# Row-tiled groups of row maxima in the last attention layer, and scores parted around the values

## The chip, the cores and the metric

The kernel runs on all 8 cores of one Trainium2 chip; each core computes one image of the batch. The metric is the device time in microseconds of the slowest core, as a median of runs.

## The reference

`x` is (8, 256, 32, 32): eight images of 256 channels and 1024 tokens. Four attention layers follow each other. Layers 0 to 2 (group norm and single-head attention twice, then an attention with narrow queries and keys) are not touched. The last one is touched:

```
tokens = x.reshape(B, C, N).transpose(0, 2, 1)
qkv = (tokens @ w_proj + b_proj).reshape(B, N, 8, 96);  q, k, v = split(qkv, 3, axis=-1)
attn = softmax(einsum('bihd,bjhd->bijh', q, k) * SCALE, axis=2)
res = einsum('bijh,bjhd->bihd', attn, v).reshape(B, N, 256)
out = res @ w_out + b_out + tokens
```

It has 8 heads of 32 channels, and the softmax runs over the keys j.

## The kernel before, in words

Every engine has its own program, written out in order, and the engines meet only at semaphores. PSUM is one tensor `banks` of 8 banks, each 128 x 512 float32.

**Blocks and steps.** The last layer is cut in 4 blocks (`BLK`): head group g (heads 0 to 3 or 4 to 7) times query chunk ch (512 queries). A block has 8 steps, one for each tile of 128 keys, so there are 32 steps (`STEPS3`). Block n is steps 8n to 8n+7.

**One step on TensorE.** `score3(s, hd)` (L770) makes the scores of 128 keys by 512 queries of one head in one bank. Its operands are stacks of 96 rows, which hold the high and low parts of q and k so that one pass gives nearly full precision, and a 97th row that subtracts each query's maximum. ScalarE's `exp3(s)` (L1036) turns the four banks into `probs3`, one activation a head. `weigh3(s-1)` (L781) multiplies the step before by the values: four matmuls with 32 output columns each, side by side in the array (the trace counts 8 records). In some steps `denominators` (L788) adds up sums of `probs3`, in steps 4, 6, ..., 22, 26 and 30.

**The maxima.** Each query's maximum must be known a block ahead. The maxima of block 0 come from `first_maxima` (L720 on TensorE, L1394 on VectorE), before the steps: four matmuls with 32 rows each, from different rows of the high parts alone, and one VectorE reduction over two banks. Those of blocks 1 to 3 are made by `row_max3(c)`, c = 0 to 95: one matmul of 96 rows (L743) for one head, one tile of 128 queries and one half of the keys, then one VectorE reduction over one bank (L1381). They use banks 5, 6 and 7 in turn. `maxima_by(s)` spreads them: 4 ahead of step 0, 5 in each of steps 0 to 11, 4 in each of steps 12 to 19. When a block's maxima are whole, `join_halves` joins them, `turn_max3` turns them (L750), ScalarE's `copy_rows` copies them (L1019) and SyncE places them by DMA as the 97th row (L414); this stood in step 8n+5, and the first score of the next block waits for it.

**The ring.** Scores use banks 0, 1 and 2 in turn (four banks once the maxima are done). A score waits until the exp that last read its bank has ended; `ring_before` works that out.

Of the kernel before, what the change touches and what calls it, by code (L numbers as in the profile page):

```python
# [21 lines left out]
ALU = mybir.AluOpType  # L22
ACT = mybir.ActivationFunctionType
AX_X = mybir.AxisListType.X
# [12 lines left out]
D = 32  # L37
# [11 lines left out]
STEPS3 = BLK * NT  # L49
RING3 = 3  # L50
PB3 = 5
PAIRS = HG * TCH
SINGLES = NCH * PAIRS
STEP_MAX = SINGLES // NT
LEAD = 4
MAX_FIRST = 4
PV_BANK, DEN_BANK, MAX_BANK = 3, 4, 5
MAX_BANKS = 3
SUM_AT = 4
# [6 lines left out]
HEADS_AT = (6, 6, 5)  # L66
ROWS_AT = 5

# [21 lines left out]
def build(nc, x, consts, small_dram, w_gn, w2, w3, out):  # L90
    ctx = ExitStack()
    with ctx:
# [127 lines left out]
        def tile(t):  # L220
            return slice(t * P, (t + 1) * P)
# [31 lines left out]
        def last_parts(l, ch, mt):  # L253
# [7 lines left out]
                 ("v", 0, 2), ("v", 0, 3), ("k", 1, 0), ("q", 1, 0), ("k", 1, 1), ("q", 1, 1)]  # L261
        UNIT_BANKS = (0, 1, 0, 1, 0, 1, 0, 1, 0, 1, 7, 4)
        BESIDE = 2
# [15 lines left out]
        def qk_before(n):  # L279

            return sum(kind != "v" for kind, _, _ in UNITS[:n])
# [16 lines left out]
        for _s in range(STEPS3):  # L298
            if _s % NT == ROWS_AT + 1 and _s // NT + 1 < BLK:
                RING.append(("rows", _s // NT + 1, 0))  # L300
            RING += [("score", _s, hd) for hd in range(HG)]

        def ring(*use):
# [6 lines left out]

        def maxima_before(s):

            return min(MAX_FIRST + (STEP_MAX + 1) * s, STEP_MAX * (s + LEAD), (BLK - 1) * SINGLES)

        def maxima_by(s):

            return range(maxima_before(s), maxima_before(s + 1))


        WIDE_FROM = min(s for s in range(STEPS3) if maxima_before(s) == (BLK - 1) * SINGLES) + 1  # L320
        four_from = RING.index(("score", WIDE_FROM, 0))
        RING_BANK = [n % RING3 if n < four_from else (MAX_BANK, 0, 1, 2)[(n - four_from) % 4] for n in range(len(RING))]

        def max_bank_number(c):
            return MAX_BANK + c % MAX_BANKS

        def max_bank(c):
            return banks[:, max_bank_number(c), :]

        def row_bank(n):  # L330
# [3 lines left out]
        def proj_bank(t):  # L334

            return banks[:, MAX_BANK + 1 + t, :]

# [94 lines left out]
        def _(pe):  # L432
# [290 lines left out]

            def row_max3(c):

                n, m = 1 + c // SINGLES, c % SINGLES
                hd, t, half = m // (NCH * TCH), m // NCH % TCH, m % NCH
                g, ch = n // NCH, n % NCH
                by_pool = STACKS[POOL_STACK] == ("q", g, (ch,))
                if m == (POOL_HEADS * NCH * TCH if by_pool else 0):  # L730
                    pe.wait_ge(*stack_of("q", g, ch))
                if m == 0:
                    if by_pool:
                        pe.wait_ge(pool_stacked, 3 * POOL_HEADS * DMA)
                    for key_chunk in range(NCH):
                        pe.wait_ge(*stack_of("k", g, key_chunk))
                if c == 0:
                    pe.wait_ge(first_done, 2 * NCH * TCH)
                if max_bank_number(c) == UNIT_BANKS[len(UNITS) - 2] and c < MAX_BANKS:
                    pe.wait_ge(unit_full, qk_before(len(UNITS) - 1))  # L740
                if c >= MAX_BANKS:
                    pe.wait_ge(max3_done, c - MAX_BANKS + 1)
                mm(max_bank(c), stacks[g][0][0:ST, ch, hd, tile(t)], stacks[g][1][0:ST, half, hd, :], start=True, stop=True).then_inc(max3_made, 1)  # L743

# [7 lines left out]
            def score3(s, hd):  # L752
                n = s // NT
                g, ch, jt = n // NCH, n % NCH, s % NT
                if jt == 0 and hd == 0:
                    if n == 0:
                        pe.wait_ge(unit_full, qk_before(len(UNITS) - 2))
                        pe.wait_ge(first_done, 2 * NCH * TCH)
                        pe.wait_ge(*stack_of("q", 0, 0))
                        for key_chunk in range(NCH):  # L760
                            pe.wait_ge(*stack_of("k", 0, key_chunk))
                    pe.wait_ge(ones_placed, g + 1)
                    pe.wait_ge(rows_placed[n], DMA)
                use, dst = ring("score", s, hd)
                before = ring_before(use)
                if before:
                    pe.wait_ge(ring3_free, before)
                if use == four_from:
                    pe.wait_ge(max3_done, (BLK - 1) * SINGLES)
                mm(dst, stacks[g][1][0:ST + 1, jt // TCH, hd, tile(jt % TCH)], stacks[g][0][0:ST + 1, ch, hd, :], start=True, stop=True).then_inc(ring3_full, 1)  # L770
# [35 lines left out]
            def project(ch, t, groups):  # L806

                last = groups[-1] * NCH + ch
                if last < BLK - 1:
                    pe.wait_ge(proj_lo, last + 2)  # L810
                else:
                    pe.wait_ge(heads_div, BLK)
                if ch:
                    pe.wait_ge(out_done, t + 1)
                elif t == 0:
                    pe.wait_ge(max3_done, (BLK - 1) * SINGLES)
                for group in groups:
                    if group * NCH + ch < BLK - 1:
                        ins = mm3(proj_bank(t), halves(out_w_both, full, group, tile(t)), halves(heads_both, full, group, chunk(ch)), group == 0, group == NG - 1)
                    else:  # L820
                        ins = mm(proj_bank(t), out_w[:, group, tile(t)], heads[:, group, chunk(ch)], start=group == 0, stop=group == NG - 1)
                if groups[-1] == NG - 1:
                    ins.then_inc(proj_made, 1)
# [19 lines left out]
            for n in range(3 + TCH, len(UNITS) - LATE):  # L843
                convolve3(n)
            turn_max3(0)
            for n in range(len(UNITS) - LATE, len(UNITS)):
                convolve3(n)
            for c in range(maxima_before(0)):
                row_max3(c)
            for s in range(STEPS3):  # L850
                n, jt = s // NT, s % NT
                maxima = list(maxima_by(s))
                for hd in range(HG):
                    score3(s, hd)
                    for c in maxima[hd:hd + 1]:
                        row_max3(c)
                for c in maxima[HG:]:
                    row_max3(c)
                if s:
                    weigh3(s - 1)  # L860
                for g in sums_at(s):
                    denominators(g)
                if jt == ROWS_AT and n + 1 < BLK:
                    turn_max3(n + 1)
            project(0, 0, range(NG))
# [12 lines left out]
        def _(act):  # L878
# [181 lines left out]
            for s in range(STEPS3):  # L1060
                n, jt = s // NT, s % NT
                exp3(s)
                if s == OUT_W_AT:
                    act.wait_ge(out_w_loaded, DMA)
                    run(out_w_both[0][:, :, :], out_w[:, :, :], ACT.Copy).then_inc(proj_hi, 1)
                if n and jt == HEADS_AT[n - 1]:
                    round_heads(n - 1)
                if jt == 0 and n:
                    copy_heads(n - 1)
                if jt == ROWS_AT and n + 1 < BLK:  # L1070
                    copy_rows(n + 1)

# [96 lines left out]
        def _(dve):  # L1169
# [207 lines left out]

            def row_max3(c):
                n, m = 1 + c // SINGLES, c % SINGLES
                dve.wait_ge(max3_made, c + 1)  # L1380
                nc.vector.tensor_reduce(half_max[:, n % 2, m // NCH, m % NCH:m % NCH + 1], max_bank(c), AX_X, ALU.max).then_inc(max3_done, 1)  # L1381
                if m == SINGLES - 1:
                    dve.wait_ge(max3_done, c + 1)
                    join_halves(n)
# [75 lines left out]
            join_halves(0)  # L1460
            for c in range(maxima_before(0)):
                row_max3(c)
            for s in range(STEPS3):
                n, jt = s // NT, s % NT
                maxima = list(maxima_by(s))
                if s % 4 == 0 and s // 4 - 1 in QUADS:
# [4 lines left out]
                if s == STEPS3 - 1:  # L1471
                    add_to_last_pair(STEPS3 - 2)
                for c in maxima[0:2]:
                    row_max3(c)
                if n == BLK - 1 and jt == DIVIDE_AT:
                    for part in range(DIVIDE_PARTS - 1):
                        invert_denominators(n - 1, part)
                elif 0 < n < BLK - 1 and 0 <= jt - DIVIDE_AT < DIVIDE_PARTS - 1:
                    invert_denominators(n - 1, jt - DIVIDE_AT)
                for c in maxima[2:]:  # L1480
                    row_max3(c)
            add_projection(0, 0)
# [57 lines left out]
```

## Time and profile before

| what | value |
|---|---|
| median of 3 runs | 346.78 us |
| lowest and highest run | 346.71 and 384.39 us |
| profiled execution, its own time | 347.27 us |
| its span, slowest core (core 7) | 345.4 us |
| span over the eight cores | 343.1 to 345.4 us |
| mean granted TensorE clock of the cores | 0.997 to 1.000 |
| TensorE busy | 332.0 us (96%) |
| VectorE busy | 237.5 us (69%) |
| ScalarE busy | 169.9 us (49%) |
| GpSimd busy | 142.2 us (41%) |

The median is the number to predict. The profiled execution ran 0.5 us above it. Busy time is summed over the whole span, so it says nothing of the order inside a step; the timeline does.

### The profile page before, as it was taken

To read this page: it belongs to the slowest core of one execution; us is meant where nothing else is said; L and a number is where in the kernel's file an instruction comes from. 1 tells how busy PE (TensorE), PEld (TensorE's weight loads), DVE (VectorE), ACT (ScalarE), POOL (GpSimd) and SP (SyncE) were. 2 spreads that over 40 slices of the span, in tenths; PEclk is the share of its full clock that TensorE was granted. 3 is DMA by queue.
4 is the path that set the end of the run, shared out by engine and by line. 5 is a ranking of instruction groups with operands and counts; after the bars stand their busy time and mean duration, and the time that the engine had idled before them with its cause. 6 is when DMAs were issued, how large, how long until landed. Compare 5 with 4: busy or idle time off the path is not lost.

```text
span 345.4 us, 4860 instructions; the slowest of 8 cores (343.1 to 345.4 us)
## 1 busy us (share of the span) xinstructions
PE 332.0 (96%) x1883; PEld 232.6 (67%) x1883; DVE 237.5 (69%) x364; ACT 169.9 (49%) x313; POOL 142.2 (41%) x97
## 2 busy tenths in 40 slices
PE   8999999999999999998799999999999999999993
PEld 6888887889787878877599767745444454433341
DVE  2666789454956894635975389498777777728972
ACT  1442465310734653334874314566555476678920
POOL 0222556200015563001892625467656776760310
PEclk9999999999999999999999999999999999999999
DMA  6730000000000000000000034578000000000002
GB/s 206 265 87 1 2 0 3 0 0 2 0 2 0 2 2 0 0 2 0 0 2 3 0 99 114 129 174 200 21 0 2 0 1 2 0 4 0 0 32 91
DMA packets 7239, 12.49 MB, mean 36 GB/s; under 512 B 1616, under 2 KB 2832, under 8 KB 7216
## 3 DMA queue, kind: packets, MB, share of 16 engines
q1 hardware_dynamic: 6736, 11.64, 12.2%
q0 software_dynamic: 192, 0.39, 0.5%
q8 instruction: 15, 0.25, 0.3%
q10 hardware_dynamic: 288, 0.15, 0.2%
q14 instruction: 8, 0.07, 0.1%
HBM read 4.80 MB, written 1.05 MB: 17 GB/s over the span
## 4 chain that ended last, share of the span: by engine, by line
PE 80%; DVE 13%; ACT 4%; issue 1%; POOL 0%; ACTq 0%; DVEq 0%
PE banks L438 33%; PE banks L770 10%; PE banks L781 9%; PE banks L743 6%; PE banks L585 5%; PE banks L788 4%; PE banks L658 3%; DVE row_max L1277 2%; DVE full_max L1279 2%; DVE half_max L1381 2%; PE banks L704 2%; DVE turned L1285 2%; ACT probs L929 2%; PE banks L706 1%; DVE bias L1275 1%
## 5 line engine op out<-in xcount | busy, mean ns | idle before, releaser
L1381 DVE TENSOR_REDUCE half_max<-banks 128x1 f32<-128x512 f32 x96 | 59.4, 680 | 20.0 <-PE banks L743 20.0
L438 PE MATMUL banks<-turned,v_hi 128*128 128x512 f32 (+1 forms) x240 | 63.3, 353 | 0.0
L770 PE MATMUL banks<-turned 97*128 97x512 f32 x128 | 49.0, 424 | 0.3 <-ACT h L1036 0.3
L1094 POOL TENSOR_TENSOR rden<-den,neg_one 128x1 f32<-128x1 f32 x24 | 13.0, 540 | 81.6 <-ACT probs L929 81.6
L1096 POOL TENSOR_TENSOR probs<-probs,rden 128x1024 f32<-128x1024 f32 x24 | 45.4, 1894 | 1.9
L438 PEld LDWEIGHTS banks<-turned,v_hi 128*128 128x128 f32 x240 | 41.2, 189 | 5.8 <-issue 0.7
L770 PEld LDWEIGHTS banks<-turned 97*128 97x128 f32 x128 | 23.2, 188 | 28.6 <-issue 13.0
L438 PE MATMUL banks<-turned,v_lo 128*128 128x512 f32 (+1 forms) x120 | 41.7, 348 | 0.0
L929 ACT ACTIVATE probs<-banks,bias 128x1024 f32<-128x1024 f32 x24 | 26.8, 1118 | 29.2 <-DVE bias L1280 25.3
L743 PE MATMUL banks<-turned 96*128 96x512 f32 x96 | 39.6, 419 | 0.5 <-DVE half_max L1381 0.3
L1285 DVE TENSOR_TENSOR turned<-banks,turned 128x512 fp32r<-128x512 f32 x48 | 30.8, 682 | 12.4 <-ACT turned L935 12.4
L935 ACT ACTIVATE turned<-banks 128x512 fp32r<-128x512 f32 x48 | 26.3, 596 | 22.4 <-PE banks L585 22.3
L585 PE MATMUL banks<-ident_mean,probs 128*128 128x128 f32 x192 | 25.7, 275 | 2.3 <-DVE turned L1285 2.3
L585 PEld LDWEIGHTS banks<-ident_mean,probs 128*128 128x128 f32 x192 | 21.6, 140 | 7.3 <-issue 3.6
L438 PE MATMUL banks<-h_hi,u_hi 128*128 128x512 f32 x64 | 25.8, 404 | 0.0
L743 PEld LDWEIGHTS banks<-turned 96*128 96x128 f32 x96 | 18.1, 189 | 10.7 <-DVE half_max L1381 8.0
L438 PE MATMUL banks<-h_hi,u_lo 128*128 128x512 f32 x64 | 25.0, 391 | 0.0
L438 PE MATMUL banks<-h_lo,u_hi 128*128 128x512 f32 x64 | 25.0, 390 | 0.0
L438 PEld LDWEIGHTS banks<-turned,v_lo 128*128 128x128 f32 x120 | 22.7, 189 | 2.9
L1277 DVE TENSOR_REDUCE row_max<-banks 128x1 f32<-128x1024 f32 x16 | 19.5, 1221 | 6.9 <-PE banks L438 6.9
L1295 DVE SCALAR_TENSOR_TENSOR xa<-banks,o_b,xa 128x512 f32<-128x512 f32 (+1 forms) x13 | 9.2, 709 | 20.9 <-PE banks L438 20.9
L1394 DVE TENSOR_REDUCE half_max<-banks 128x2 f32<-128x1024 f32 x16 | 18.5, 1216 | 5.3 <-PE banks L720 5.2
(199 smaller groups left out, 637.5 us busy)
## 6 DMA issues: line engine op xcount, KB each, us to landing
turned<-u_lo SPq DMA_DIRECT2D x24, 64.0 KB, 2.0
turned<-v_lo SPq DMA_DIRECT2D x12, 128.0 KB, 2.3
turned<-v_hi SPq DMA_DIRECT2D x12, 128.0 KB, 2.3
turned<-u_hi SPq DMA_DIRECT2D x18, 64.0 KB, 2.0
xa<-in_x SPq DMA_DIRECT2D x2, 512.0 KB, 6.8
raw<-in_w SPq DMA_DIRECT2D x4, 256.0 KB, 5.4
raw<-in_w SPq DMA_DIRECT2D x2, 512.0 KB, 6.7
out<-xa SPq DMA_DIRECT2D x4, 256.0 KB, 2.7
```

Of the source, the lines that this page charges most:

```text
L438: ins = mm(dst, lhs[i], rhs[j], start=first and n == 0, stop=last and n == 2)
L585: ins = nc.tensor.transpose(turn_bank(half)[:, j, :], probs[:, it % PB, tile(half * TCH + j)], ident)
L743: mm(max_bank(c), stacks[g][0][0:ST, ch, hd, tile(t)], stacks[g][1][0:ST, half, hd, :], start=True, stop=True).then_inc(max3_made, 1)
L770: mm(dst, stacks[g][1][0:ST + 1, jt // TCH, hd, tile(jt % TCH)], stacks[g][0][0:ST + 1, ch, hd, :], start=True, stop=True).then_inc(ring3_ ...
L781: ins = mm(banks[D * hd:D * (hd + 1), PV_BANK, :], v3[:, jt, (n // NCH * HG + hd) * D:(n // NCH * HG + hd + 1) * D], probs3[s % PB3][:, hd ...
L929: run(probs[:, it % PB, :], pair(2 * (it % 2)), ACT.Exp, bias=bias[:, it:it + 1], scale=SCALE_C if l < 2 else 1.0, accum_out=den[:, it:it ...
L935: run(turned_half(0, it, half), turn_bank(half), ACT.Copy).then_inc(turned_hi[l], 1)
L1096: tt(probs[:, it % PB, :], probs[:, it % PB, :], rden[:, it:it + 1].to_broadcast([P, N]), ALU.mult).then_inc(p_done[l], 1)
L1277: link(nc.vector.tensor_reduce(row_max[:, at], pair(2 * (it % 2)), AX_X, ALU.max))
L1285: tt(turned_half(1, it, half), turn_bank(half), turned_half(0, it, half).bitcast(F32), ALU.subtract).then_inc(turned_lo[l], 1)
L1381: nc.vector.tensor_reduce(half_max[:, n % 2, m // NCH, m % NCH:m % NCH + 1], max_bank(c), AX_X, ALU.max).then_inc(max3_done, 1)
L1394: nc.vector.tensor_reduce(of_heads[:, at:at + 2, t], banks[:, first:first + 2, :], AX_X, ALU.max).then_inc(first_done, 1)
```

## The change

The 96 maxima of blocks 1 to 3 become 24 groups (`MAX_GROUPS`). A group is one tile of 128 queries and one half of the keys for all four heads: four matmuls of 32 rows, one for each head, from different rows of the high parts, as `first_maxima` has them. VectorE reduces a group with two reductions over two banks each. Group 0 is made ahead of the last three projection units, group s+1 at the beginning of step s, for s = 0 to 22.

Banks: heads 2 and 3 of every group use banks 4 and 5. Heads 0 and 1 of a group use one of two pairs, (0, 1) and (6, 7). Scores of step s use the two pairs too: heads 0 and 1 the one, heads 2 and 3 the other, which is the pair that group s+1 has just used; the roles change every step. While there are groups, a step's scores are parted: heads 0 and 1 ahead of the values and denominators, heads 2 and 3 behind them. From step 23 on all four stand ahead again, in banks 4, 5, 0 and 1. Values and denominators move to banks 2 and 3. The turn of a block's maxima and their copy move from step 8n+5 to step 8n+7, ahead of that step's scores and exps. The last two units of the projection use banks 0 and 3 instead of 7 and 4.

```diff
-PV_BANK, DEN_BANK, MAX_BANK = 3, 4, 5
-MAX_BANKS = 3
+BLOCK_GROUPS = NCH * TCH
+MAX_GROUPS = (BLK - 1) * BLOCK_GROUPS
+PV_BANK, DEN_BANK, PROJ_BANK = 2, 3, 6
+TURN_PAIRS, MAX_PAIR = ((0, 1), (6, 7)), (4, 5)
...
-ROWS_AT = 5
+ROWS_AT = NT - 1
...
-        UNIT_BANKS = (0, 1, 0, 1, 0, 1, 0, 1, 0, 1, 7, 4)
+        UNIT_BANKS = (0, 1, 0, 1, 0, 1, 0, 1, 0, 1, 0, 3)
...
+        def max_pair(group, of):
+            return MAX_PAIR if of else TURN_PAIRS[(group - 1) % 2]
+        def ring_bank(kind, of, hd):
+            if kind == "rows":
+                return PROJ_BANK if of == BLK - 1 else ring_bank("score", NT * of - 1, 1)
+            if of + 1 >= MAX_GROUPS:
+                return (4, 5, 0, 1)[hd]
+            return (*TURN_PAIRS[(of + 1) % 2], *TURN_PAIRS[of % 2])[hd]
+        RING_BANK = [ring_bank(*use) for use in RING]
...
-            def row_max3(c):
...
-                if c >= MAX_BANKS:
-                    pe.wait_ge(max3_done, c - MAX_BANKS + 1)
-                mm(max_bank(c), stacks[g][0][0:ST, ch, hd, tile(t)], stacks[g][1][0:ST, half, hd, :], start=True, stop=True).then_inc(max3_made, 1)
+                else:
+                    pe.wait_ge(ring3_free, ring("score", group - 2, 1)[0] + 1)
+                if group == BLOCK_GROUPS:
...
+                for hd in range(HG):
+                    if group and hd == 2:
+                        pe.wait_ge(max3_done, 2 * group)
+                    rows = slice(D * hd, D * (hd + 1))
+                    ins = mm(banks[:, max_pair(group, hd // 2)[hd % 2], :], qk3[g][0][0][rows, tile(ch * TCH + t)], qk3[g][1][0][rows, chunk(half)],
+                             start=True, stop=True)
+                    if hd % 2:
+                        ins.then_inc(max3_made, 1)
...
-                if use == four_from:
-                    pe.wait_ge(max3_done, (BLK - 1) * SINGLES)
+                if hd == 2 and s + 1 < MAX_GROUPS:
+                    pe.wait_ge(max3_done, 2 * (s + 1) + 1)
+                if hd == 0 and s + 1 == MAX_GROUPS:
+                    pe.wait_ge(max3_done, 2 * MAX_GROUPS)
...
+            group_maxima(0)
...
-                for hd in range(HG):
+                ahead = range(2) if s + 1 < MAX_GROUPS else range(HG)
+                if s + 1 < MAX_GROUPS:
+                    group_maxima(s + 1)
+                if jt == ROWS_AT and n + 1 < BLK:
+                    turn_max3(n + 1)
+                for hd in ahead:
                     score3(s, hd)
-                    for c in maxima[hd:hd + 1]:
-                        row_max3(c)
-                for c in maxima[HG:]:
-                    row_max3(c)
                 if s:
                     weigh3(s - 1)
                 for g in sums_at(s):
                     denominators(g)
-                if jt == ROWS_AT and n + 1 < BLK:
-                    turn_max3(n + 1)
+                for hd in range(len(ahead), HG):
+                    score3(s, hd)
...
+                if jt == ROWS_AT and n + 1 < BLK:
+                    copy_rows(n + 1)
...
+            def group_maxima(group):
+                n, t, half = 1 + group // BLOCK_GROUPS, group % BLOCK_GROUPS // NCH, group % NCH
+                of_heads = half_max[:, n % 2, :, half].rearrange("p (h t) -> p h t", h=HG)
+                for of in range(2):
+                    dve.wait_ge(max3_made, 2 * group + of + 1)
+                    first = max_pair(group, of)[0]
+                    nc.vector.tensor_reduce(of_heads[:, 2 * of:2 * of + 2, t], banks[:, first:first + 2, :], AX_X, ALU.max).then_inc(max3_done, 1)
+                if group % BLOCK_GROUPS == BLOCK_GROUPS - 1:
+                    dve.wait_ge(max3_done, 2 * (group + 1))
                     join_halves(n)
...
+                if s + 1 < MAX_GROUPS:
+                    group_maxima(s + 1)
```

## Rows read from the trace of the kernel before

**Rows 1.** The page's table of busy time: engine, share of the span, instructions.
```profile
PE 332.0 (96%) x1883; PEld 232.6 (67%) x1883; DVE 237.5 (69%) x364; ACT 169.9 (49%) x313; POOL 142.2 (41%) x97
```

**Rows 2.** Chain of work that ended last, in order: start, us, engine, line.
```profile
255.04 0.99 PE banks L781 x8
...
258.58 1.00 PE banks L781 x8
259.58 0.86 PE banks L788 x8
```

**Rows 3.** Groups of instructions by line: busy us, mean ns | idle before.
```profile
L1381 DVE TENSOR_REDUCE half_max<-banks 128x1 f32<-128x512 f32 x96 | 59.4, 680 | 20.0 <-PE banks L743 20.0
...
L743 PE MATMUL banks<-turned 96*128 96x512 f32 x96 | 39.6, 419 | 0.5 <-DVE half_max L1381 0.3
...
L1394 DVE TENSOR_REDUCE half_max<-banks 128x2 f32<-128x1024 f32 x16 | 18.5, 1216 | 5.3 <-PE banks L720 5.2
...
L720 PE MATMUL banks<-u_lo,u_hi 32*128 32x512 f32 x32 | 4.1, 494 | 0.1
```

**Rows 4.** Timeline of one step with four maxima: start, us, engine, line.
```profile
285.16 1.06 PE L781 MATMUL banks<-probs3b,raw 128*32 128x512 f32 x8
286.16 0.50 PE L770 MATMUL banks<-turned 97*128 97x512 f32 x1
...
286.50 0.40 PE L743 MATMUL banks<-turned 96*128 96x512 f32 x1
...
286.78 2.07 ACT L1036 ACTIVATE probs<-banks 128x512 f32<-128x512 f32 x4 [1.00 <-PE banks L770]
...
288.22 1.06 PE L781 MATMUL banks<-h,raw 128*32 128x512 f32 x8
```

**Rows 5.** Timeline around block 0's maxima, the form that the change uses.
```profile
205.23 0.39 PE L438 MATMUL banks<-turned,v_lo 128*128 128x512 f32 x1
...
205.54 0.51 PE L720 MATMUL banks<-u_lo,u_hi 32*128 32x512 f32 x4
...
205.98 0.50 PE L704 MATMUL banks<-h_hi,w_qkv_hi 128*128 128x512 f32 x1
...
207.79 11.58 DVE L1394 TENSOR_REDUCE half_max<-banks 128x2 f32<-128x1024 f32 x10
```

**Rows 6.** Timeline where a score waits for an exp to free its bank.
```profile
300.73 2.07 ACT L1036 ACTIVATE h<-banks 128x512 f32<-128x512 f32 x4 [0.99 <-PE banks L770]
...
301.38 0.50 PE L770 MATMUL banks<-turned 97*128 97x512 f32 x1 [0.30 <-ACT h L1036]
301.81 0.16 PEld L781 LDWEIGHTS banks<-probs3b,raw 128*32 128x32 f32 x8 [0.24 <-issue]
```

**Rows 7.** Turn, copy and placing of block 2's maxima (timeline; last row: L414's landings).
```profile
278.85 0.38 PE L750 MATMUL banks<-ident_mean,head_max 128*16 128x128 f32 x2
...
279.16 0.50 PE L770 MATMUL banks<-turned 97*128 97x512 f32 x1
...
279.27 0.27 ACT L1019 ACTIVATE u_w_hi<-banks 16x128 fp32r<-16x128 f32 x1 [0.68 <-PE banks L750]
...
DMA to landing us min/median/max: 1.7/1.8/3.7
```

**Rows 8.** Timeline from the projection's end to step 2; last row: a copy in step 8.
```profile
224.24 0.86 PE L743 MATMUL banks<-turned 96*128 96x512 f32 x3
...
225.03 0.68 ACT L1013 ACTIVATE probs3b<-banks,small 128x512 f32<-128x512 f32 x1
...
232.82 0.50 PE L770 MATMUL banks<-turned 97*128 97x512 f32 x1
...
258.50 0.65 ACT L1065 ACTIVATE v_w_hi<-out_w 128x512 fp32r<-128x512 f32 x1
```

**Rows 9.** Timeline: first score of step 24; chain: start of the output projection.
```profile
311.08 1.21 PE L770 MATMUL banks<-turned 97*128 97x512 f32 x4
...
330.62 1.58 PE banks L438 x6
```

More of the change, by code:

```diff
@@ L49 @@
 STEPS3 = BLK * NT
-RING3 = 3
 PB3 = 5
 PAIRS = HG * TCH
[L53 to L56, printed above, removed]
-PV_BANK, DEN_BANK, MAX_BANK = 3, 4, 5
-MAX_BANKS = 3
+BLOCK_GROUPS = NCH * TCH
+MAX_GROUPS = (BLK - 1) * BLOCK_GROUPS
+PV_BANK, DEN_BANK, PROJ_BANK = 2, 3, 6
+TURN_PAIRS, MAX_PAIR = ((0, 1), (6, 7)), (4, 5)
 SUM_AT = 4
@@ L298, in build @@
         for _s in range(STEPS3):
-            if _s % NT == ROWS_AT + 1 and _s // NT + 1 < BLK:
+            if _s % NT == ROWS_AT and _s // NT + 1 < BLK:
                 RING.append(("rows", _s // NT + 1, 0))
             RING += [("score", _s, hd) for hd in range(HG)]
+        def max_pair(group, of):
[7 more added lines that the diff above has]
+        RING_BANK = [ring_bank(*use) for use in RING]
         def ring(*use):
@@ L309, in ring_before @@
             return max((n + 1 for n in range(use) if RING_BANK[n] == RING_BANK[use]), default=0)
[L311 to L328, printed above, removed]
         def row_bank(n):
@@ L334, in proj_bank @@
         def proj_bank(t):
-            return banks[:, MAX_BANK + 1 + t, :]
+            return banks[:, PROJ_BANK + t, :]
         def rows_turned(n):
@@ L722, in first_maxima @@
                         ins.then_inc(first_made, 1)
-            def row_max3(c):
-                n, m = 1 + c // SINGLES, c % SINGLES
-                hd, t, half = m // (NCH * TCH), m // NCH % TCH, m % NCH
+            def group_maxima(group):
+                n, t, half = 1 + group // BLOCK_GROUPS, group % BLOCK_GROUPS // NCH, group % NCH
                 g, ch = n // NCH, n % NCH
[L729 to L737, printed above, removed]
+                if group == 0:
                     pe.wait_ge(first_done, 2 * NCH * TCH)
-                if max_bank_number(c) == UNIT_BANKS[len(UNITS) - 2] and c < MAX_BANKS:
+                elif group == 1:
                     pe.wait_ge(unit_full, qk_before(len(UNITS) - 1))
-                if c >= MAX_BANKS:
-                    pe.wait_ge(max3_done, c - MAX_BANKS + 1)
-                mm(max_bank(c), stacks[g][0][0:ST, ch, hd, tile(t)], stacks[g][1][0:ST, half, hd, :], start=True, stop=True).then_inc(max3_made, 1)
+                else:
+                    pe.wait_ge(ring3_free, ring("score", group - 2, 1)[0] + 1)
+                if group == BLOCK_GROUPS:
+                    pe.wait_ge(unit_hi, len(UNITS))
+                for hd in range(HG):
[6 more added lines that the diff above has]
+                        ins.then_inc(max3_made, 1)
             def turn_max3(n):
@@ L755, in score3 @@
                 if jt == 0 and hd == 0:
[L756 to L761, printed above, removed]
+                    if STACKS[POOL_STACK] == ("q", g, (ch,)):
+                        pe.wait_ge(pool_stacked, 3 * POOL_HEADS * DMA)
+                    pe.wait_ge(*stack_of("q", g, ch))
+                    for key_chunk in range(NCH):
+                        pe.wait_ge(*stack_of("k", g, key_chunk))
                     pe.wait_ge(ones_placed, g + 1)
@@ L815, in project @@
                 elif t == 0:
-                    pe.wait_ge(max3_done, (BLK - 1) * SINGLES)
+                    pe.wait_ge(max3_done, 2 * MAX_GROUPS)
+                    pe.wait_ge(*rows_copied(BLK - 1))
                 for group in groups:
@@ L845, in _ @@
             turn_max3(0)
+            group_maxima(0)
             for n in range(len(UNITS) - LATE, len(UNITS)):
                 convolve3(n)
-            for c in range(maxima_before(0)):
-                row_max3(c)
             for s in range(STEPS3):
                 n, jt = s // NT, s % NT
-                maxima = list(maxima_by(s))
-                for hd in range(HG):
+                ahead = range(2) if s + 1 < MAX_GROUPS else range(HG)
[4 more added lines that the diff above has]
+                for hd in ahead:
                     score3(s, hd)
-                    for c in maxima[hd:hd + 1]:
-                        row_max3(c)
-                for c in maxima[HG:]:
-                    row_max3(c)
                 if s:
@@ L1069, in _ @@
                     copy_heads(n - 1)
-                if jt == ROWS_AT and n + 1 < BLK:
-                    copy_rows(n + 1)
         @block.gpsimd
@@ L1375, in _, with group_maxima @@
             split_input(3, 0)
[L1378 to L1383, printed above, removed]
+            def group_maxima(group):
+                n, t, half = 1 + group // BLOCK_GROUPS, group % BLOCK_GROUPS // NCH, group % NCH
+                of_heads = half_max[:, n % 2, :, half].rearrange("p (h t) -> p h t", h=HG)
[5 more added lines that the diff above has]
+                    dve.wait_ge(max3_done, 2 * (group + 1))
                     join_halves(n)
@@ L1460, in _ @@
             join_halves(0)
-            for c in range(maxima_before(0)):
-                row_max3(c)
+            group_maxima(0)
             for s in range(STEPS3):
                 n, jt = s // NT, s % NT
-                maxima = list(maxima_by(s))
+                if s + 1 < MAX_GROUPS:
+                    group_maxima(s + 1)
                 if s % 4 == 0 and s // 4 - 1 in QUADS:
@@ L1472, in _ @@
                     add_to_last_pair(STEPS3 - 2)
-                for c in maxima[0:2]:
-                    row_max3(c)
                 if n == BLK - 1 and jt == DIVIDE_AT:
@@ L1479, in _ @@
                     invert_denominators(n - 1, jt - DIVIDE_AT)
-                for c in maxima[2:]:
-                    row_max3(c)
             add_projection(0, 0)
```

## The prediction, made before the change was run

> **What bounds the kernel now.** I read the busy table first [rows 1]: TensorE is busy for 96% of the span. That share alone says little, so I went on to the chain of work that ended last; from 231 us on it is almost wholly TensorE, one step behind the other [rows 2]. The groups by line give what the change can take: 96 maxima matmuls and 96 reductions, against 32 and 16 of the new form [rows 3]. The timeline of one step shows how they lie: scores and maxima alternate, eight matmuls from 286.16 to the values at 288.22, which is 2.06 us; the values take 1.00 (285.16 to 286.16) [rows 4], a denominator 0.86 more [rows 2]. So a step with four maxima lasts 3.06 us, and one with five 3.54 (values at 255.04 and 258.58) [rows 2]; in the first ScalarE has 2.07 of work and idles 1.00 [rows 4]. Before the change TensorE sets the pace, and exps and reductions fit beside it.
>
> In what follows a is the start of score (s,2), the third score of step s. I build the new step out of such rows and ask which loop closes last.
>
> **Part 1, TensorE's own work.** Removed: of 2.06 us, the four maxima. Four scores alone are 2.06 less 4 x 0.235 = 1.12 (six even distances of 0.235, with 0.34 after a switch [rows 4] and 0.31 at the last one [rows 5]). Added: a group of four row-tiled matmuls, 0.44 from its start to the next full matmul (205.54 to 205.98), and 0.31 from the full matmul ahead of it [rows 5]. Parting the scores puts a second score directly behind a switch. The sum of the new order is group 0.44, scores 0.34 + 0.32, values 1.00, scores 0.34 + 0.31 = 2.75 us, against 3.06 now and 3.54 with five maxima. By TensorE's work alone the maxima phase would get faster by 0.31 to 0.79 us a step.
>
> **Part 2, ScalarE's loop, the cost of the parting.** Score (s+1,0) goes to the bank of (s,2), and (s+1,1) to that of (s,3). Before, the bank awaited was that of three scores earlier and free. Now scores (s,2) and (s,3) are the last thing that TensorE issues in a step, and after only the group (until a + 0.65 + 0.44 = a + 1.09) the next scores want their banks back. The exp of (s,2) starts 0.62 after the score (286.16 to 286.78) [rows 4]. One exp from start to the release of a score that waits is 0.65 (300.73 to 301.38), and a chained one starts 0.49 later (four in 2.07) [rows 6]. So score (s+1,0) starts at a + 1.27 and (s+1,1) at a + 0.62 + 0.49 + 0.65 = a + 1.76. Behind a score that has waited, the values start 0.43 later (301.38 to 301.81) [rows 6], so at 2.19, and score (s+1,2) at **a + 3.19**. That is 0.44 more than Part 1 gives. A denominator step lasts 0.86 longer, 4.05, for it lies behind the wait, not beside it.
>
> **Part 3, VectorE's loop.** Removed: 96 reductions; a chain of them runs four in 2.5. Added: 48 over two banks, 1.16 each (ten in 11.58) [rows 5], about 2.3 a step. Group s+2's heads 2 and 3 wait for both reductions of group s+1: a group's result is there some 0.54 after it starts (0.50 and 0.04), then 1.16 + 1.22 and 0.05 for release, 2.97 after the group began. With a period of 3.19 they are never late. Were they the last, the wait of length d stands in TensorE's row: P = 2.75 + d and d = 0.65 + 2 x 1.16 - P, so P = 2.86. Scores (s,2) wait for the first reduction, some 1.8 after the group, and are issued 2.54 after it: no cost. The inversions of the denominators, one pass in each of six steps, each about as long as a pass over one bank, 0.68 [rows 3], fall in VectorE's idle time of some 0.8 a step. If that cover were gone, they would cost up to 6 x 0.68 = 4 us.
>
> **Part 4, turn and rows.** In steps 7 and 15 the turn goes to a bank that is free only at a + 1.76. Its matmul to the end of the copy is 0.69 (278.85 to 279.27, and 0.27) [rows 7], and score (s,1) waits for it: a + 2.50 instead of 1.76, so +0.74 twice, 1.5 us. The DMA that places them lands 1.8 later, at most 3.7 [rows 7]: a + 4.3 against a first score of the next block at a + 0.74 + 3.19 + 1.27 = a + 5.2. Hidden; at 3.7 it would cost 1.0 each. In step 23 nothing hides it: that step has no group and four scores together, but ScalarE copies only behind exp (22,3), at a + 1.72 to 1.99, the rows land at a + 3.85, and the values would have let score (24,0) start at a + 3.2. Cost 0.65, up to 2.5 at the slowest landing. Queued behind that copy are the exps of step 23, behind the waiting score all of TensorE. In step 8 ScalarE also rounds the output weights, 0.65 [rows 8], and copies heads, about as long as an exp, so the exps of step 9 begin at a + 1.72 + 1.25 = a + 2.97; the second of them ends at 4.1, and the exp of (9,2), which could start at 3.19 + 0.62 = 3.8, starts 0.3 late.
>
> **Part 5, the start.** Group 0 costs 0.44 ahead of the last three units; the last unit's copy on ScalarE then ends at 225.03 + 0.68 + 0.44 = 226.15 [rows 8]. The unit moved to bank 0 waits for ScalarE's copy of the unit two ahead of it, which has a whole unit between to hide in: taken as nothing, at most one copy, 0.68 [rows 8]. Exps (0,0) and (0,1) end at 227.3, and release group 2. Group 1 starts at 224.24 + 0.44 = 224.7, so its reductions release group 2's second half at 227.7. Then 0.44, scores 0.66, values 1.00: score (1,2) at 229.8. Before, the 4 + 5 + 5 single maxima held this stretch back by VectorE's pace, and step 2 began only at 232.82 [rows 8]; here it begins at 229.8 + 1.27 = 231.1. Gain 1.7 us.
>
> **The sum.** From score (1,2) at 229.8, 21 periods to step 22: 21 x 3.19 = 67.0; ten denominators, 8.6; turns 1.5; step 8, 0.3: score (22,2) at 307.2. Score (24,0) at 307.2 + 3.85 = **311.05**; before it was at 311.08 [rows 9]. From there both kernels do the same, 19.5 us to the output projection at 330.62 [rows 9]. What the maxima gave is taken by ScalarE's loop. The profiled 347.27 would become 347.2; against the median of 346.78 shown, which lies 0.5 below, the forecast is **346.8 us**.
>
> **A rule weighed.** The trace has the row-tiled group at 0.44 us for what takes 4 x 0.235 = 0.94 as separate matmuls [rows 4, 5]. The Trainium skill ("TensorE: Matmul & The Clock Gate", Part 3: Packing small matmuls) gives a measured speedup of 3.07 for four row tiles with 512 columns; as an estimate from that page the group would take 0.31 and not 0.44. Against the change speaks "TensorEngine Tiling (Array Packing)", Key Properties: a change of tiling mode drains the engine; the step has four such changes where it had two. The distances of 0.31 into a group and 0.44 out of it contain this already, and by either page the group ends before a + 1.27, so the forecast stays; by the speedup the first rival's lower end would be a further 21 x 0.13 = 2.7 us lower, by the drain the second rival is the likelier.
>
> **The rivals.**
> *TensorE or VectorE sets the pace.* If exps are released earlier than I compose, the period falls to VectorE's 2.86 or TensorE's 2.75: 21 x 0.33 = 6.9 or 21 x 0.44 = 9.2 us less, **339.9 or 337.6**. For it speaks that TensorE is the whole chain now; against it that each link of Part 2 is a measured row, and ScalarE can't start before the score is there. The sum's own variation, 0.08 a period, is 1.7 us.
> *The groups don't overlap.* If the wait between the pairs, or two new pairs of banks, breaks the packing, a group takes 0.44 + 3 x 0.235 = 1.15. It decides as soon as a group exceeds 0.44 + 0.18 = 0.62, since the scores then come later than a + 1.27; at 1.15 score (s+1,0) starts at 1.80, the values at 2.46, the period is 3.46: 21 x 0.27 = 5.7, so **352.5**, slower. Against it, 32 of 32 in block 0 overlap [rows 3, 5]; there, no wait stands inside a group.
> *Late rows.* Landings of 3.7 at all three block changes: 1.0 + 1.0 + 1.9 = 3.9, **350.7**. One of four landings was that long.
>
> **Chances.** Forecast 0.57; first rival 0.20, half of it at TensorE's end; groups that don't overlap 0.13; late rows 0.10. The range reaches from between VectorE's pace and the forecast, 341, to the second rival, 352.5. 2% is 6.9 us, about what this kernel's measurement can tell from no change: faster by over 2% 0.14 (most of the first rival), slower by over 2% 0.11 (the second with late rows or slow reductions), within it 0.75.
>
> **What would show it.** In the new profile: periods of 3.2 and 4.05 us; scores (s,0) and (s,1) with idle ahead of them that the exps end, some 0.2 and 0.3 us; values 0.43 behind; a group within 0.44; no wait of a group's second pair for VectorE; score (1,2) near 229.8; step 24 near 311. Wrong would be: waits on reductions, a period under 3.0, or idle ahead of the first score of blocks 1 and 2.

## The result and the profile after

The changed kernel takes **350.94 us** (median of 4 runs, 350.49 to 351.40) against 346.75 us before in the same runs: a ratio of 1.0116, 95% interval 1.0102 to 1.0130. The forecast was 346.8 us in a range of 341.0 to 352.5. The time lies in the range, within 2% and 4.1 us above the forecast: a small loss where none was forecast. In some executions (384.39 us of the kernel before is one) the cores of one die run at a lower clock and the time is 20 to 40 us longer; these stand in the ranges and medians below, but not in the ratios.

The profiled execution took 350.49 us. Its cores differ more than those before (343.1 to 345.4 us, clock 0.997 to 1.000). The list of cores: span and mean granted TensorE clock.

```profile
core 0: 346.8 us, clock 0.985
core 1: 344.5 us, clock 0.998
core 2: 346.3 us, clock 0.993
core 3: 348.7 us, clock 0.979
core 4: 343.9 us, clock 1.000
core 5: 342.5 us, clock 1.000
core 6: 345.4 us, clock 0.995
core 7: 346.0 us, clock 0.994
```

The cores at 0.998 and above need 342.5 to 344.5 us; before, the median of the cores was 345.0. The slowest has the lowest clock. The page of that core, core 3, shows where (40 slices of 8.7 us):

```profile
PE 333.5 (96%) x1883; PEld 220.8 (63%) x1883; DVE 235.5 (68%) x316; ACT 171.1 (49%) x313; POOL 140.6 (40%) x97
...
PEclk9999999999999999999999999956999999999999
```

The busy table is that of [rows 1] almost to the digit and tells nothing. The clock row has two low slices, 226 to 244 us: steps 0 to 4 of the last layer. The next lines are three stretches, on core 3, on core 5 and then on core 7 of the kernel before: the stretch and its length, TensorE's busy time (and its instructions), granted clock, share of the DMA engines and GB/s.

```profile
224.00:228.00 4.00, 3.35 (x16) 1.00 0.36 90
228.00:240.00 12.00, 12.00 (x42) 0.52 0.88 205
240.00:248.00 8.00, 7.97 (x44) 0.87 0.35 84
```
```profile
224.00:228.00 4.00, 3.35 (x15) 1.00 0.42 100
228.00:240.00 12.00, 11.96 (x68) 1.00 0.86 202
240.00:248.00 8.00, 7.78 (x46) 1.00 0.29 68
```
```profile
224.00:228.00 4.00, 3.69 (x14) 1.00 0.50 120
228.00:240.00 12.00, 11.80 (x54) 1.00 0.86 202
```

Both cores wait 0.65 us of the 4 ahead of 228; the kernel before waited 0.31 there and kept its clock. On core 3 the clock then goes to its lower level, 1.2 GHz, until about 242; on core 5 it stays at 2.4 GHz and 68 matmuls run where core 3 runs 42. The chain of core 3 shows the price, start and length:

```profile
228.77 1.15 PE banks L763 x2
229.92 1.87 PE banks L774 x8
231.79 1.15 PE banks L763 x2
...
243.92 0.99 PE banks L774 x8
```

The values take 1.87 us instead of 1.00, a pair of scores 1.15. From 243.92 on the values take 0.99 again. From group 1 to the values of step 5 core 3 needs 225.20 to 250.90, core 5 224.41 to 244.80: 25.70 against 20.39, a loss of **5.3 us** in one place. What the metric loses is less, as it compares slowest cores: 348.7 on core 3 against 344.5 on core 1, the slowest that kept its clock, is 4.2 us.

The new step itself stands in core 5's timeline, the counterpart of [rows 4] (L763 score, L732 group, L774 values, L781 denominators, L1029 exp, L1377 reduction):

```profile
264.35 1.06 PE L774 MATMUL banks<-h,raw 128*32 128x512 f32 x8
265.35 0.73 PE L763 MATMUL banks<-turned 97*128 97x512 f32 x2
...
265.88 1.09 ACT L1029 ACTIVATE probs<-banks 128x512 f32<-128x512 f32 x2 [0.75 <-PE banks L763]
266.01 0.50 PE L732 MATMUL banks<-v_lo,v_hi 32*128 32x512 f32 x4
266.54 0.98 PE L763 MATMUL banks<-turned 97*128 97x512 f32 x2
266.56 2.36 DVE L1377 TENSOR_REDUCE half_max<-banks 128x2 f32<-128x1024 f32 x2
...
267.45 1.07 PE L774 MATMUL banks<-probs,raw 128*32 128x512 f32 x8
268.33 1.04 PE L781 MATMUL banks<-probs3a,ones 128*32 128x512 f32 x8
...
271.41 1.07 PE L774 MATMUL banks<-raw 128*32 128x512 f32 x8
```

From values to values the period is 3.10 us, and 3.96 with denominators. Score (s+1,0) starts 1.19 behind (s,2) and the values 2.10 behind it. By TensorE's own order that score could start 0.44 behind the group, at 1.10 (266.45), so the exp holds it back by only 0.09; the second score, held until 1.67 (267.02), sets when the values start. VectorE's two reductions end in time. This is Part 2 of the prediction.

### The profile page after: what moved, and what is told of

Its sections match the earlier page's. It is cut to its first block, busy times and chain, and to the rows that moved or that the text cites. A ratio compares the mean times of both kernels' runs of the same rounds, so it can differ in the third digit from the quotient of the medians.

```text
span 348.7 us, 4834 instructions; the slowest of 8 cores (342.5 to 348.7 us)
## 1 busy us (share of the span) xinstructions
PE 333.5 (96%) x1883; PEld 220.8 (63%) x1883; DVE 235.5 (68%) x316; ACT 171.1 (49%) x313; POOL 140.6 (40%) x97
## 4 chain that ended last, share of the span: by engine, by line
PE 78%; DVE 13%; ACT 5%; issue 2%; POOL 0%; DVEq 0%
PE banks L430 33%; PE banks L763 13%; PE banks L774 9%; PE banks L577 5%; PE banks L781 3%; PE banks L650 3%; PE banks L732 3%; DVE row_max L1270 2%; DVE full_max L1272 2%; PE banks L696 2%; DVE turned L1278 2%; ACT probs L922 2%; PE banks L698 1%; DVE bias L1268 1%; PE banks L712 1%
## 5 line engine op out<-in xcount | busy, mean ns | idle before, releaser
L1377 DVE TENSOR_REDUCE half_max<-banks 128x2 f32<-128x1024 f32 x48 | 56.6, 1221 | 31.6 <-PE banks L732 30.9
L763 PE MATMUL banks<-turned 97*128 97x512 f32 x128 | 52.4, 480 | 2.2 <-ACT probs3a L1029 1.1
L763 PEld LDWEIGHTS banks<-turned 97*128 97x128 f32 x128 | 22.4, 199 | 45.1 <-issue 17.0
L1270 DVE TENSOR_REDUCE row_max<-banks 128x1 f32<-128x1024 f32 x16 | 19.5, 1222 | 7.0 <-PE banks L430 7.0
L1390 DVE TENSOR_REDUCE half_max<-banks 128x2 f32<-128x1024 f32 x16 | 18.5, 1216 | 5.3 <-PE banks L712 5.2
L1029 ACT ACTIVATE probs<-banks 128x512 f32<-128x512 f32 x28 | 15.1, 611 | 8.8 <-PE banks L763 8.8
L1029 ACT ACTIVATE h<-banks 128x512 f32<-128x512 f32 x28 | 15.1, 612 | 5.5 <-PE banks L763 5.4
```

Of the source, the lines that this page charges most:

```text
L1029: run(probs3[s % PB3][:, hd, :], src, ACT.Exp, scale=SCALE_D).then_inc(ring3_free, 1)
L1270: link(nc.vector.tensor_reduce(row_max[:, at], pair(2 * (it % 2)), AX_X, ALU.max))
L1377: nc.vector.tensor_reduce(of_heads[:, 2 * of:2 * of + 2, t], banks[:, first:first + 2, :], AX_X, ALU.max).then_inc(max3_done, 1)
L1390: nc.vector.tensor_reduce(of_heads[:, at:at + 2, t], banks[:, first:first + 2, :], AX_X, ALU.max).then_inc(first_done, 1)
```

## The experiments

Ratios are to the kernel before, run beside each. One thing is needed to read the medians: in about a third of the executions of the kernel before (13 of 44 in the first two batches), and of some others, one core, at times two, had a mean clock of 0.988 to 0.990 and the time was 2 to 3 us longer. No profile shows such a core in the kernel before or in the first experiment, so its place isn't known. Where I compare two experiments I use the runs without such a core: 346.44 us (5 of 10) for the first, against 347.22 for the kernel before beside it.

### Fill the waits of step 0

```diff
                 for hd in ahead:
                     score3(s, hd)
+                if s == 0:
+                    pe.wait_ge(rows_done, 1)
+                    fill(3)      # 128-row matmuls into the values' bank
...
                 for hd in range(len(ahead), HG):
                     score3(s, hd)
+                if s == 0:
+                    fill(1)
```

> The changed kernel with four filler matmuls in step 0, written to the values' bank, which is not yet in use: three behind scores (0,0) and (0,1), where TensorE waits for VectorE, one behind score (0,3), where it waits for ScalarE. Nothing else differs. Theory, the clock: on core 3 of the changed kernel the granted clock falls to 0.50 from about 228 to 242 us, on cores 4 and 5 it doesn't, and their spans are 343.9 and 342.5 against 348.7; what it did just before it fell is wait, 0.65 us of every 4 in 224 to 228. With the waits filled the clock stays near 1.0 on all cores and the time is 345.5 to 346.5 us. Rival, the loop: the new steps themselves are slower on every core, and the clock only comes on top now and then: 350 us or more, by the fillers' own time above the changed kernel's 350.9.

Measured: 347.56 us median (346.31 to 348.91, 10 runs), ratio 0.9992 (0.9957 to 1.0027). All eight cores of the profile stand at 0.999 or 1.000 with spans of 342.6 to 344.6 us. Core 3, columns as above:

```profile
224.00:228.00 4.00, 4.00 (x20) 1.00 0.39 94
228.00:240.00 12.00, 11.94 (x70) 1.00 0.83 196
```

The fillers fill the waits and leave the values where they were: from group 1 to the values of step 0 this core needs 4.03 us (224.84 to 228.87), core 5 of the changed kernel 4.04 (224.41 to 228.45). Four idle-time matmuls take away the loss against the kernel before. The clock theory holds, as the rival asked for 350 or more, but the median lies 1.1 us above the expected range: five of the ten runs have a core at 0.989 and take 348.4 to 348.9 us, which the theory doesn't explain. The other five have a median of 346.44, within it.

### A wait in the kernel before

```diff
+                if s == 0:
+                    pe.wait_ge(max3_done, maxima_before(0))
                 for hd in range(HG):
                     score3(s, hd)
```

> The kernel before, with one wait added: TensorE waits ahead of score (0,0) until VectorE has reduced the four leading maxima, some 1.5 us with nothing to do at about 226 us. Nothing of the change is in it. Theory, waiting at this place lets the granted clock fall: some cores show a clock of 0.5 for 4 to 16 us from about 228 us on, and the time rises by 3 to 5 us, more than the wait itself, to 350 or more. Rival, what lowers the clock in the changed kernel is the row-tiled work or the other banks, not the wait: no core falls in this stretch, and the time is at most 1 us above the kernel before.

Measured: 349.85 us (348.02 to 371.78, 11 runs), ratio 1.0047 (1.0020 to 1.0075). Seven of the eight cores of the profile lose the clock at this place. Core 7, columns as above:

```profile
224.00:228.00 4.00, 2.39 (x9) 0.96 0.49 120
228.00:232.00 4.00, 4.00 (x13) 0.61 0.88 208
232.00:236.00 4.00, 3.90 (x20) 1.00 0.88 206
```

There are no row-tiled groups for blocks 1 to 3 and no new banks in this kernel. A wait here is enough to lower the clock. The rise of 2.6 us (1.6 by the ratio) is below the 3 to 5 that were expected: the low clock lasts 3 to 4 us on five cores and about 7 on two, not 14. Nor is all of it the clock: from the first maxima ahead of step 0 to the values of step 0, core 3, which kept its clock, needs 8.50 us (225.65 to 234.15), against 7.58 on core 7 of the kernel before (224.24 to 231.82). So the wait itself costs 0.9; the seven other cores need 9.2 to 10.5.

### Fillers on a quarter of the array

The fillers of the first experiment with 32 rows instead of 128 (`w_qkv3[0][0:D, ...], h_hi[0:D, ...]`).

> As e1_fill, but the four filler matmuls use 32 rows each, a quarter of the array, for the same time. Theory, what counts is that TensorE isn't waiting: clock and time as in e1_fill, no core at 0.5 in 224 to 248 us, 346.3 to 347. Rival, what counts is how much of the array works: cores fall as in the changed kernel, 350 to 351.

Measured: 346.79 us (346.37 to 388.96, 10 runs), ratio 0.9974 (0.9945 to 1.0002). The time is that of the full fillers (346.44 without a core near 0.99), but the expectation of the clock missed in part. Core 0 of the profile:

```profile
224.00:228.00 4.00, 4.00 (x19) 1.00 0.40 98
228.00:232.00 4.00, 4.00 (x18) 0.69 0.82 188
232.00:236.00 4.00, 4.00 (x22) 0.88 0.89 203
```

It has no idle time at all in these stretches and still falls, for 3 to 4 us; three of the ten runs have a core at 0.995, none of the ten with full fillers. So filling the waits does nearly all of it, but idle time isn't the whole story; what else counts stays open.

### Every group twice

```diff
-                    ins = mm(... one head ...)
                     if hd % 2:
+                        for of in (hd - 1, hd) * (2 if group else 1):
+                            ins = mm(... head of, same bank ...)
                         ins.then_inc(max3_made, 1)
```

> As e1_fill, and every matmul of groups 1 to 23 is issued twice (into the same bank, the second result is the one that counts). Theory, ScalarE's loop sets the period: the group may last 0.24 us longer without moving the next scores much, since score (s+1,1) waits for an exp anyway (a + 1.68 against a + 1.43 by TensorE alone): at most 0.1 us a period, under 2 us in all against e1_fill. Rival, TensorE's own work sets the period: 23 groups by 0.24 to 0.44 us, so 5.5 to 10 us slower than e1_fill.

Measured: 346.92 us, ratio 0.9968 (0.9934 to 1.0002); without the runs with a core near 0.99 346.7, 0.3 us above the first experiment. The group lasts longer (0.68 and not 0.53 us to the score behind it), and the values start no later: 1.44 behind the group (271.65 to 273.09) for 1.45 in the changed kernel (269.96 to 271.41).

```profile
271.65 0.74 PE L734 MATMUL banks<-v_lo,v_hi 32*128 32x512 f32 x8
272.33 0.83 PE L764 MATMUL banks<-turned 97*128 97x512 f32 x2
...
273.09 1.06 PE L775 MATMUL banks<-raw 128*32 128x512 f32 x8
```

92 more matmuls cost 0.3 us in all, no more than the runs scatter. On a TensorE that shows 96% busy, that work was not what set the time.

### Shorter exps for heads 2 and 3

```diff
+                    wide = CH // 2 if hd >= 2 and PB3 <= s < MAX_GROUPS - 1 else CH
-                    run(probs3[s % PB3][:, hd, :], src, ACT.Exp, ...)
+                    run(probs3[s % PB3][:, hd, 0:wide], src[:, 0:wide], ACT.Exp, ...)
```

> As e1_fill, but in steps 5 to 22 the exps of heads 2 and 3 take only the first 256 of their 512 columns; the other half of these probabilities is left as the buffer had it. ScalarE's loop is made shorter by some 0.2 us an exp, TensorE's and VectorE's work stays. Theory, ScalarE's loop sets the period: it falls from 3.09 to TensorE's 2.75 or VectorE's 2.86 us in 18 steps, so 4 to 6 us less than e1_fill. Rival, TensorE or VectorE sets it: no change, within 1 us of e1_fill.

Measured: 340.63 us (340.38 to 343.98, 4 runs), ratio 0.9795 (0.9730 to 0.9860), so 5.9 us less than the first experiment without runs near 0.99. The period without denominators goes to 2.76 (257.14 to 259.90):

```profile
257.14 1.06 PE L774 MATMUL banks<-probs3a,raw 128*32 128x512 f32 x8 [0.51 <-ACT probs L1046]
...
258.80 0.51 PE L732 MATMUL banks<-v_lo,v_hi 32*128 32x512 f32 x4
259.24 0.73 PE L763 MATMUL banks<-turned 97*128 97x512 f32 x2
...
259.90 1.06 PE L774 MATMUL banks<-probs3b,raw 128*32 128x512 f32 x8
...
262.96 2.36 DVE L1388 TENSOR_REDUCE half_max<-banks 128x2 f32<-128x1024 f32 x2 [1.25 <-PE banks L732]
263.53 1.06 PE L774 MATMUL banks<-h,raw 128*32 128x512 f32 x8
...
265.19 0.68 PE L732 MATMUL banks<-v_lo,v_hi 32*128 32x512 f32 x4
...
266.46 1.06 PE L774 MATMUL banks<-probs,raw 128*32 128x512 f32 x8
```

The 2.75 of Part 1 is there once ScalarE's loop is out of the way, but only in four of the nine periods without denominators (2.74 to 2.76). The other five are 2.88 to 2.95, as from 263.53 to 266.46, and in each of them the group takes 0.63 to 0.70. The one at 265.19 begins ahead of the end of the reductions of the group before it (265.32), on which its second pair waits. That is VectorE's loop of Part 3, summed at 2.86, and it closes next. ScalarE's loop is what took the gain; with it gone VectorE's would have kept part of it.

### All four scores ahead again

`ahead = range(HG)` in every step, with the fillers.

> As e1_fill, but all four scores of a step stand ahead of the values, as in the kernel before; groups, banks and tiling stay. Scores (s,2) and (s,3) then wait for the first reduction of group s+1, 1.8 us behind the group's start, with TensorE idle for 0.7 us of it. Theory from the loops: group, reduction 1.81, scores 0.34 + 0.43, values 1.00: a period of 3.58 and not 3.10, so 22 x 0.48 = 10 us slower than e1_fill, 356 to 357. Rival, the parting is what costs (it puts the exps on the path, which here are covered by the values): as fast as e1_fill or faster.

Measured: 353.27 us (352.65 to 353.56, 4 runs), ratio 1.0152 (1.0116 to 1.0189), 6.8 us above the first experiment. The scores of heads 2 and 3 wait for the reduction, as the theory has it, and the period is 3.55 (261.36 to 264.91) for 3.58 expected:

```profile
260.73 0.70 PE L763 MATMUL banks<-turned 97*128 97x512 f32 x2 [0.74 <-DVE half_max L1387]
...
261.36 1.07 PE L774 MATMUL banks<-probs3a,raw 128*32 128x512 f32 x8
...
264.91 1.07 PE L774 MATMUL banks<-probs3b,raw 128*32 128x512 f32 x8
```

The sum of 10 us was too high: in this order the turns and ScalarE's copies at the block changes cost nothing (the steps with a turn and step 8 last 4.40 like the others with denominators), which gives 2.5 us back: 0.82 twice, 0.67 and 0.15. The parting pays for itself; the groups alone would have made the kernel 1.5% slower.

### The denominators behind the scores

```diff
-                for g in sums_at(s):
-                    denominators(g)
                 for hd in range(len(ahead), HG):
                     score3(s, hd)
+                for g in sums_at(s):
+                    denominators(g)
```

> As e1_fill, but the denominators of steps 4 to 22 stand behind scores (s,2) and (s,3) and not ahead of them. Theory, ScalarE's loop: in these ten steps TensorE then has about 1 us of work beside the exps of heads 2 and 3, so the wait of 0.34 us ahead of scores (s+1,0) and (s+1,1) goes, and a denominator step lasts about 3.75 us and not 3.95, a gain of 2 us against e1_fill. Rival, the order inside a step doesn't matter as TensorE is busy 96%: no change; or the additional switch between tilings costs what the wait gives back: within 0.5 us.

> The changed kernel with the denominators behind scores (s,2) and (s,3), and without the filler matmuls. Theory, the two costs are separate: the loop's gain of 4.4 us stays, and the clock falls again in steps 1 to 4 on some core in nearly every run: 346 to 347. Rival, the clock in e4_den_behind had nothing to do with the fillers: 342.

Measured, with fillers: **342.0 us** (341.65 to 342.05, 4 runs), ratio 0.9810 (0.9763 to 0.9857). Without: 346.57 us (344.68 to 378.81, 10 runs), ratio 0.9963 (0.9930 to 0.9995), with a core at 0.980 in most runs (in the profiled one two of them). The two costs add up, as expected: 4.6 us for the clock, for 4.5 between the changed kernel and the first experiment. A step with denominators lasts 3.75 (260.04 to 263.79), to the digit:

```profile
260.04 1.06 PE L774 MATMUL banks<-probs3b,raw 128*32 128x512 f32 x8
...
261.70 1.07 PE L781 MATMUL banks<-probs,ones 128*32 128x512 f32 x8
262.69 0.51 PE L732 MATMUL banks<-v_lo,v_hi 32*128 32x512 f32 x4
...
263.79 1.06 PE L774 MATMUL banks<-h,raw 128*32 128x512 f32 x8
```

But the gain against the first experiment is 4.4 and not 2 us. The distances from values to values say where the rest is: the denominators also cover ScalarE's extra work in steps 6 to 8, 14 to 16 and 22 to 24 (for instance 3.76 against 4.62 between the values of steps 7 and 8).

### The changed kernel and the best one again

> The changed kernel itself, unchanged, timed again so that it stands beside the next kernel on one chip. Theory: 350 to 351.5 us, with at least one core at a clock of 0.98 or 0.985 in nearly every run. Rival, that its first four runs fell together by chance: some of its runs show no core below 0.995 and take 346 us.

> The kernel of e4_den_behind again (fillers in step 0, denominators behind scores (s,2) and (s,3)), for the interval: 342 us, 8 to 9 us under the changed kernel and 1.5 to 2.0% under the kernel before. If the fillers only moved the clock's fall to other runs, some of its runs would lie at 346 or more.

Measured: the changed kernel 350.48 us, ratio 1.0083 (1.0051 to 1.0114), again with a core at 0.979 to 0.985; the best one 342.27 us (341.51 to 342.38), ratio 0.9851 (0.9821 to 0.9881), no core below 0.996. So the version with fillers and late denominators is 1.5 to 1.9% faster than the kernel before and 2.3% faster than the changed one.

## Why the prediction was right in its loops and missed one cost

**What bounds it, Parts 1 to 3: right.** The group is out of the way 0.09 ahead of the score behind it (0.18 by the prediction), score (s+1,0) follows (s,2) by 1.19, ScalarE's loop ends last. Doubled groups, halved exps and moved denominators each moved the time as that loop says. The period was mis-sized by little, 3.10 for 3.19: the row of 0.62 from score to exp was that of a step's first exp, which starts 0.61 after its score in the changed kernel too (266.54 to 267.15); the exp of (s,2) starts 0.53 after its score (265.35 to 265.88). Why the two differ no run shows. Over 21 periods that is 1.9 us.

**Part 4, turn and rows: the terms were too small.** A step with a turn lasts 3.92 (core 5, scores (6,2) and (7,2) at 246.65 and 250.57), where the prediction has 3.19 + 0.74 = 3.93; above the measured period of 3.10 a turn costs 0.82. At the first block change (steps 8 and 9) the loss is 0.67, not 0.3, and the second loses 0.15, for which I had nothing. The reason is a wait that I left out: the first values of a block wait until ScalarE has copied the heads out of their bank. In the first experiment, core 1:

```profile
257.99 0.63 ACT L1070 ACTIVATE v_w_hi<-out_w 128x512 fp32r<-128x512 f32 x1
258.50 0.60 ACT L1045 ACTIVATE probs<-banks 128x512 f32<-128x512 f32 x1
...
259.25 1.06 PE L774 MATMUL banks<-probs3a,raw 128*32 128x512 f32 x8 [0.60 <-ACT probs L1045]
```

Score (24,0) comes 4.26 behind (22,2) on core 5, not 3.85: ScalarE does another copy (L1051, 0.63) ahead of that of the rows, which starts at 307.56, 2.02 behind (22,2) and not 1.72. The DMAs landed in 1.7 to 1.8, and the "late rows" did not come.

**The sum.** On core 5 from score (1,2) at 229.45 to (22,2) at 305.53 are 76.1 us against 77.4 predicted, and from (24,0) at 309.79 to the output projection at 329.33 are 19.54 against 19.5 [rows 9]. The period, too long by 1.9 in all, and the terms of Part 4, too short by 1.1 up to (24,0), partly cancel, which was luck. On cores that keep the clock the change loses nothing, as summed.

**The step that failed is Part 5 with its "Gain 1.7 us".** I let TensorE wait for VectorE and ScalarE in steps 0 and 1 and counted these waits by their length alone, at a clock of 1.0 throughout; no rival had another clock. The lengths came true: from group 1 to score (1,2) core 5 needs 5.04 us, for 5.1 summed. But on five of eight cores the waits cost the clock, up to 5.3 us on one core, and the metric takes the slowest: all nine runs of the changed kernel that enter the ratios had such a core, at 0.979 to 0.985. The first and the second experiment show it from both sides. The rivals of the prediction, faster by TensorE's pace, groups that don't overlap, late rows, all stayed away. The times of the last two lie close to the measured 350.94 (350.7 for late rows, 352.5 for groups that don't overlap), and the groups that don't overlap made the range's upper end. That the time fell inside the range is luck: what moved it there was in no part of the prediction.

**Both pages of the Trainium skill** weighed in the prediction, "TensorE: Matmul & The Clock Gate" (Part 3) and "TensorEngine Tiling (Array Packing)" (Key Properties), stand as weighed: the group ends before ScalarE's loop by either. The trace has 0.44 from the group to the next full matmul (258.80 to 259.24 in the run with shorter exps), not the 0.31 estimated from the first. What bears on the failed step is the Trainium skill's page "TensorE: Matmul & The Clock Gate", Part 1: activity releases the throttle, and a TensorE that has been idle goes back to the lower clock. The trace agrees on the levels, 1.00 and 0.50. It doesn't agree that activity releases it: core 3 was busy for 12.00 of 12 us from 228 to 240 with a granted clock of 0.52, and here the measurement decides.

## What to carry to other kernels

Order inside a step can cost what the work saves: ask of each buffer how soon behind the start of its last reader the next writer is issued, and put long work of the writer's engine that depends on neither (here the denominators) between the two. And a wait of TensorE is not worth its length only: where a change opens gaps at a transition between stages, look at the granted clock of every core behind it, for the slowest core sets the time; a few idle matmuls in the gap cost nothing here.

## What the runs showed of the hardware that was not expected

- Waits of 0.65 us in 4 brought TensorE from 2.4 to 1.2 GHz on five of eight cores, for 3 to 14 us, and the same program left the other three alone; what sets the cores apart stays open. Waits of 0.31 to 0.42 in 4 left all eight alone in the kernel before.
- Once low, the clock stayed low while TensorE was busy for 12.00 of 12 us (core 3, 228 to 240).
- A quarter of the array as filler held the clock on seven cores, and not on the eighth, which was busy for 4.00 of 4 us like the others.
- A semaphore wait between the two pairs of a group didn't break their overlap: with the second pair's wait satisfied, four matmuls take 0.50 us together, for 0.51 in [rows 5].
